# Attention and SwiGLU on one core: the loops over pairs of groups written out

**Trace summary.** How to read it: one execution, slowest core, us unless ns; L and a number is a source line. 1 busy time by engine, 2 the same in 40 slices (tenths; PEclk the granted TensorE clock), 3 DMA queues, 4 the chain that set the end, 5 groups by cost and what they waited for, 6 DMA issues and landing times.

```text
span 835.6 us, 18056 instructions
## 1 busy us (share of the span) xinstructions
PE 746.2 (89%) x4856; PEld 239.4 (29%) x4856; DVE 729.0 (87%) x1363; ACT 595.8 (71%) x1171; POOL 110.6 (13%) x205
## 2 busy tenths in 40 slices
PE   4597999989998999989998999979998899999996
PEld 2221232323232232323232232323232232323252
DVE  7597999979998899979998899969998999999831
ACT  2432778867876778867876778857886778877864
POOL 3155433407000000000000000000000000000000
PEclk9796999999999899999999899999999999999999
DMA  6301221212110001111110001111010111110021
GB/s 204 90 4 48 55 63 30 68 32 66 30 29 21 19 22 30 28 31 29 30 29 21 20 21 30 28 31 29 23 36 10 28 24 29 29 29 1 2 64 38
DMA packets 29220, 30.35 MB, mean 36 GB/s; under 512 B 6672, under 2 KB 21264, under 8 KB 29008
## 3 DMA queue, kind: packets, MB, share of 16 engines
q1 hardware_dynamic: 27552, 25.05, 11.0%
q0 software_dynamic: 720, 2.36, 1.0%
q10 hardware_dynamic: 864, 2.15, 0.7%
HBM read 23.12 MB, written 6.03 MB: 35 GB/s over the span
## 4 chain that ended last, share of the span: by engine, by line
PE 63%; DVE 18%; issue 9%; ACT 6%; SPq 1%; DMA 1%; DVEq 1%; ACTq 0%
PE acc_ps L934 24%; PE banks L848 17%; DVE mx L686 15%; PE banks L865 8%; PE banks L940 5%; ACT probs L532 5%; PE banks L949 3%; PE banks L957 2%; PE banks L818 1%; PE banks L974 1%; PE banks L824 1%; DVE gated L732 1%; DMA y_all<-in_x 1%; ACT th L581 0%; PE banks L965 0%
## 5 line engine op out<-in xcount | busy, mean ns | idle before, releaser
L686 DVE TENSOR_REDUCE mx<-banks 128x1 f32<-128x512 f32 x1024 | 632.9, 683 | 47.2 <-PE banks L848 31.2
L532 ACT ACTIVATE probs<-banks 128x512 f32<-128x512 f32 x1024 | 541.9, 601 | 170.9 <-PE banks L865 150.1
L848 PE MATMUL banks<-ka,qa 48*128 48x512 bf16 x1024 | 301.2, 390 | 36.1 <-DVE mx L686 21.3
L865 PE MATMUL banks<-qc,kc 51*128 51x512 bf16 x1024 | 313.0, 387 | 17.8 <-ACT probs L532 13.8
L934 PE MATMUL acc_ps<-probs,v_grp 128*32 128x512 f32 x2048 | 276.0, 612 | 0.0
L848 PEld LDWEIGHTS banks<-ka,qa 48*128 48x128 bf16 x1024 | 77.3, 94 | 352.6 <-DVE mx L686 286.3
L865 PEld LDWEIGHTS banks<-qc,kc 51*128 51x128 bf16 x1024 | 76.1, 94 | 78.9 <-ACT probs L532 74.7
L418 POOL TENSOR_TENSOR neg_max<-row_max,nought 128x16 bf16<-128x16 f32 x31 | 6.9, 222 | 510.1 <-DVE row_max L692 510.1
L934 PEld LDWEIGHTS acc_ps<-probs,v_grp 128*32 128x32 f32 x2048 | 40.6, 108 | 59.0 <-issue 46.1
L940 PE MATMUL banks<-xn_T,w_ffn 128*128 (+1 forms) x192 | 54.3, 405 | 1.3
L940 PEld LDWEIGHTS banks<-xn_T,w_ffn 128*128 128x128 f32 x192 | 32.6, 189 | 24.8 <-DVE mx L686 15.2
(11 more groups left out here) (90 smaller groups left out, 266.7 us busy)
## 6 DMA issues: line engine op xcount, KB each, us to landing
qa<-q_parts SPq DMA_DIRECT2D x32, 96.0 KB
qc<-q_parts SPq DMA_DIRECT2D x64, 48.0 KB
q_parts<-part POOLq DMA_DIRECT2D x9, 256.0 KB, 3.7
y_all<-in_x SPq DMA_DIRECT2D x4, 512.0 KB, 9.7
qa<-q_parts SPq DMA_DIRECT2D x32, 64.0 KB
qc<-q_parts SPq DMA_DIRECT2D x64, 32.0 KB
out<-y_all SPq DMA_DIRECT2D x8, 256.0 KB, 2.3
ka<-k_parts SPq DMA_DIRECT2D x32, 48.0 KB
```

The source lines that it names most:

```text
L532: nc.scalar.activation(probs[:, s % SLOTS, j, :], banks[:, score_bank(G * s + j), :], ACT.Exp, scale=SCALE).then_inc(exp_done, 1)
L686: nc.vector.tensor_reduce(out=mx[:, h, col, k:k + 1], in_=ps, op=ALU.max, axis=AX.X).then_inc(max_done, 1)
L848: nc.tensor.matmul(ps, qa[par][rows, j // 2, t * P:(t + 1) * P], ka[par][rows, k * W:(k + 1) * W], start=True, stop=True).then_inc(a_ready, 1)
L865: nc.tensor.matmul(banks[:, score_bank(u), :], kc[par][rows, kt * P:(kt + 1) * P], qc[par][rows, h, j // 2, :], start=True, stop=True).the ...
```

**Old kernel.**

| what | before |
|---|---|
| median of 3 runs | 840.81 us (837.9 to 842.76) |
| the profiled execution's own time | 837.63 us |
| its span | 835.6 us |
| PE busy | 746.2 us (89%) |
| DVE busy | 729.0 us (87%) |
| ACT busy | 595.8 us (71%) |
| POOL busy | 110.6 us (13%) |
| mean granted TensorE clock | 0.971 |
| instruction queue q14 | 72 packets, 0.59 MB |

**Reference program.**

```python
x  = hidden_states                       # (4, 1024, 128) f32
xn = layernorm(x)
# attention: 16 heads of 32, 4 kv heads, each shared by 4 heads, rotary tables
q, k, v = xn @ Wq.T + bq, xn @ Wk.T + bk, xn @ Wv.T + bv
q, k = q * cos + rotate_half(q) * sin, k * cos + rotate_half(k) * sin
scores = einsum('bthd,bshd->btsh', q, repeat(k, 4)) * HD ** -0.5
probs  = softmax(scores, axis=2)
attn   = einsum('btsh,bshd->bthd', probs, repeat(v, 4)) @ Wo.T + bo
# feed-forward, hidden size 384, int weights times 1/127
ffn = (silu(xn @ w_gate.T) * (xn @ w_up.T)) @ w_down.T
return x + attn + ffn
```

**Modification.** On all five engines the loop over pairs of groups is replaced by a Python loop that writes the groups out one after the other. The calls inside are the same. A wait for a value that was computed from the loop's counter is now a wait for a constant, and the two slices that were addressed by a register are addressed by constants.

```diff
@@ sync
-            with sp.Fori(0, NG // 2 - 1) as pair:
-                group(pair * 2, 0, 3)
-                group(pair * 2 + 1, 1, 3)
-            group(NG - 2, 0, 2)
-            group(NG - 1, 1, 1)
+            for g in range(NG):
+                group(g, g % 2, min(3, NG - g))
@@ gpsimd
-            with pool.Fori(0, NG // 2 - 3) as pair:
-                group(pair * 2 + 4, 0)
-                group(pair * 2 + 5, 1)
+            for g in range(KV, NG - 2):
+                group(g, g % 2)
@@ scalar
-            with act.Fori(0, NG // 2 - 1) as pair:
-                group(pair * 2, 3)
-                group(pair * 2 + 1, 3)
-            group(NG - 2, 2)
-            group(NG - 1, 1)
+            for g in range(NG):
+                group(g, min(3, NG - g))
@@ vector
-                chunk = y_all[:, bass.ds(g * CT, CT), :]
+                chunk = y_all[:, g * CT:(g + 1) * CT, :]
...
-            with dve.Fori(0, NG // 2 - 1) as pair:
-                group(pair * 2, ORDER)
-                group(pair * 2 + 1, ORDER)
-            group(NG - 2, ORDER)
-            group(NG - 1, LAST_ORDER)
+            for g in range(NG):
+                group(g, ORDER if g < NG - 1 else LAST_ORDER)
@@ tensor
-                                            xn_T[:, bass.ds(g * CH, CH)], start=True, stop=True)
+                                            xn_T[:, g * CH:(g + 1) * CH], start=True, stop=True)
...
-            with pe.Fori(0, NG // 2 - 1) as pair:
-                group(pair * 2, pair, 0, 3)
-                group(pair * 2 + 1, pair, 1, 3)
-            group(NG - 2, NG // 2 - 1, 0, 2)
-            group(NG - 1, NG // 2 - 1, 1, 1)
+            for g in range(NG):
+                group(g, g // 2, g % 2, min(3, NG - g))
```

**After the run.** Run time went down by 3.6%.

The written-out kernel takes 809.53 us (median of four runs, 808.58 to 810.64); the kernel before took 839.79 us beside it. The ratio is 0.9637, with an interval of 0.9603 to 0.9671: some 30 us are gone.

The account below looks back on a forecast made before the run. It took the kernel as bound by a chain through PE, DVE and ACT with little slack: 840.8 us less 31 for returns, perhaps 1 less for register work, 1 back for doubt, about 810 us; 802 to 824 eight times in ten.

Parts of the forecast that it names:

- The returns cost 31 us in six pieces: At the six returns to the loop's top: about 31 us in all, some 5 us each, would go.
- Straight code runs no slower than the loop's: At the step from the loop into group 14: 44.3 us, nothing added, so straight code with constant waits costs nothing extra.
- The counter-case: Sixteen groups of straight code: every engine runs dry once per group, fourteen times 5 us, about 880 us; slower given 0.05.
- The register work behind the waits: Register arithmetic behind the loop's waits: removing it would gain perhaps 1 us more, 0.1 us a group.
- The 1 us that was added back for doubt: In the sum for the whole kernel: 1 us put back onto the forecast time as an allowance for doubt.
- All engines stand at once: At the returns: every engine stalls together on issue; ACT stood seven times for 20.5 us, DVE six times for 14.0.
- The rest of each return is refilling the banks and the clock's dips: At each return: what the issue stall leaves of the 5 us is refilling banks and clock dips; not sized separately.

**Why the prediction was right in its sum, and where its terms were off.**

The main cause: at each of the six returns to the loop's top, VectorE stood for 2.2 to 2.5 us and ScalarE for 2.9 to 4.5 us because the code there had to be brought in again, and each return cost the three coupled engines about 5 us. Writing the groups out took away 30 us (839.79 to 809.53 us). Keeping every loop and its register work and only announcing the branch ahead took away the same (809.39 us); keeping the register work without the branch cost nothing (808.36 us).

One return of the kernel before, on VectorE and then on ScalarE (start, us, instruction, idle time before it), and the code packets recorded from 645 to 652 us:

```profile
647.67 1.89 DVE L686 TENSOR_REDUCE mx<-banks 128x1 f32<-128x512 f32 x3 [2.40 <-issue]
```
```profile
647.45 1.09 ACT L532 ACTIVATE probs<-banks 128x512 f32<-128x512 f32 x2 [3.00 <-issue]
650.00 0.60 ACT L532 ACTIVATE probs<-banks 128x512 f32<-128x512 f32 x1 [1.47 <-issue]
```
```profile
q14 instruction: 6, 0.05, 2.4%
```

Both engines stand in the same stretch, and code is arriving in it.

**The returns cost 31 us in six pieces: right.** The prediction read this from one add per group: 44.4 us apart inside an iteration, 48.2 across the first return. The six return steps are 48.2 to 51.0 us long, 30.2 us together over six of 44.4. After the change fourteen such steps are shorter by 29.6 us together. Reading a period off one regular instruction, inside and across the suspected boundary, gave the size without any model of the fetch.

**Straight code runs no slower than the loop's: right.** It rested on the step out of the loop into the straight code of group 14, 44.3 us. All steps of the first fourteen are now 44.4 to 44.8. The counter-case, every engine running dry once per group in straight code (880 us), did not come; the kernel that fetched the most code, 1.15 MB, written out with the register work kept, was as fast as any.

**The register work behind the waits was worth perhaps 1 us: not found.** This is the term that was mis-sized. The straight kernel that kept it took 808.36 us, no more than the one without it (809.53). The 1 us that was added back for doubt cancelled it, so the sum still came out at 810; that is luck.

**All engines stand at once: half right.** The prediction had the stall on every engine. With the loop put back on one engine and the others written out, VectorE's loop cost 20 us, ScalarE's 26, TensorE's 2 (18.6, 27.3 and 2.2 us in the fourteen steps of the profiled executions). The first two do not add up (46 against 30). That both stood in the same stretch in the kernel before is the likely reason; with either loop alone the granted clock also fell at five of the six returns (to 0.96 in the step with VectorE's, to between 0.93 and 0.97 with ScalarE's), against three in the kernel before. TensorE stood there too, but it waited for the other two: with its loop alone the queues carried 40 packets of code, against 66 in the written-out kernel, while a loop on VectorE or ScalarE added 24 or 23. SyncE's and GpSimd's loops were not put back alone.

The Trainium skill, in "Runtime: NRT & Kernel Launch", section "Instruction fetch mechanics", says that code is prefetched in sequence only, and that a taken branch to a target outside the two pages held forces a fetch before anything can run. The runs agree: the stall is there with the branch unannounced, with four packets for each return of VectorE's loop alone, and absent when code falls through (44.3 us for the step out of the loop). The same section gives TensorE four times the instruction memory of the others. With the loop on TensorE alone, the queue that carries its code (38 packets with its groups written out, 12 with its loop) was empty from 175 to 700 us, which fits; that its loop stayed resident for this reason was not tested by itself.

**The rest of each return is refilling the banks and the clock's dips: right, and the clock's part can be sized.** Windows of the kernel before, one step inside an iteration and two across returns (busy us by engine, then the granted clock, DMA share, GB/s):

```profile
112.40:156.80 44.40, 42.41 (x292) 13.35 (x290) 42.81 (x77) 35.65 (x71) 16.94 (x19) 1.00 0.17 47
156.80:205.00 48.20, 43.10 (x292) 13.40 (x290) 42.97 (x78) 35.83 (x71) 16.96 (x19) 1.00 0.16 43
249.70:299.90 50.20, 45.30 (x292) 13.47 (x290) 43.13 (x77) 35.79 (x71) 2.01 (x9) 0.93 0.09 25
```

VectorE's and ScalarE's work is the same to 0.4 us in all three. A return at full clock (1.00) makes the step 3.8 us longer; where the granted clock fell (0.93) it is 5.8, and PE's busy time is 2.2 us longer for the same matmuls. Three of the six returns had such a fall. PE's timeline at one of them:

```profile
552.82 0.39 PE L848 MATMUL banks<-ka,qa 48*128 48x512 bf16 x1 [1.72 <-DVE mx L686]
...
553.73 1.06 PE L934 MATMUL acc_ps<-probs,v_grp 128*32 128x512 f32 x8
...
556.63 0.39 PE L865 MATMUL banks<-qc,kc 51*128 51x512 bf16 x1 [1.30 <-ACT probs L532]
557.81 0.39 PE L848 MATMUL banks<-ka,qa 48*128 48x512 bf16 x1 [0.80 <-DVE hid L735]
...
558.91 1.93 PE L934 MATMUL acc_ps<-probs,v_grp 128*32 128x512 f32 x8
```

PE waited 1.72, 1.30 and 0.80 us for the stalled engines, and the eight matmuls with v then took 1.93 us in place of 1.06. The granted clock is 0.50 from 558.9 to 560.8 us, the lower of the clock's two levels (1.2 GHz), and 1.00 from 553.7 to 554.8. Three returns without a fall cost 12.0 us over 44.4 a step and three with one 18.2; so by estimate the falls made up about 6 of the 30 us. In the written-out kernel every one of the first fourteen steps shows a clock of 1.00.

**What to carry to other kernels.**

Where a hardware loop's engines are coupled, compare one regular instruction's period inside an iteration with its period across the return; the difference, added up over the returns, was what the loop cost here (30.2 us, with 30 gained). If the stall there is issue on several engines, announcing the branch (one instruction at the loop's top) gave the whole gain here without the longer code, 809.39 us against 809.53, and so may be tried before writing the loop out. A loop on an engine that does not fetch again at its return (TensorE here) can stay; one on an engine with a quarter of its time idle (ScalarE here) was still almost as dear as all of them together, 26 us against 30.

**What the runs showed that was not expected.**

- Constant waits in place of waits from registers bought nothing: 18,018 instructions with no loop branch ran in 808.36 us, 13,613 in 809.53 us.
- The kernel that kept its loops and announced their branches showed only 24 packets of code, fewer than any other, and none from 160 to 700 us. So its code stayed with the engines between iterations, as far as packets show it. It lost time in one place: the step from group 14 to 15, behind the loop, took 51.6 us in place of 48.8. ScalarE's timeline shows one stall of issue there, and code arrives in that stretch again (four packets on q14 and one on q8 from 735 to 750 us). That the announcement made the code behind the loop come late is a reading that no run tests:

```profile
743.67 1.09 ACT L532 ACTIVATE probs<-banks 128x512 f32<-128x512 f32 x2 [2.08 <-issue]
```
